# Three chunks of image 1 in the opening instead of eight, and a table of its own for the first step

### What is the reference?

```python
def reference(x, qk_w, qk_b, v_w, v_b, proj_w, proj_b, temperature):      # x: (16, 384, 64, 64) float32
    n = group_norm(x, groups=32, eps=1e-5)                                # no affine part
    v = conv1x1(n, v_w, v_b).reshape(B, 12, 32, 4096)
    qk = conv1x1(mean_2x2(n), qk_w, qk_b).reshape(B, 2, 12, 32, 1024)
    q, k = qk[:, 0], qk[:, 1]
    q = q / max(norm(q, axis=-1), 1e-12)
    k = k / max(norm(k, axis=-1), 1e-12)
    attn = softmax(einsum('bhdn,bhen->bhde', q, k) * temperature, axis=-1)
    out = einsum('bhde,bhen->bhdn', attn, v).reshape(B, 384, 64, 64)
    return x + conv1x1(out, proj_w, proj_b)
```

### Which lines change?

`EARLY` goes from 8 to 3: the opening takes chunks 0 to 2 of image 1 alone. Intake events are now numbered through, from chunk 0 of the next image on (n // 8 is the image, n % 8 the chunk). Step 0 has a table of its own, `catch_up`: chunks 3 to 7 of image 1 in its first eight units, image 1's group statistics and chain from unit 7 on, and the eight chunks of image 2 from unit 7 to unit 23. `first` keeps its 19 slots, with the chain and the three chunks placed anew; the steps from 1 on use `steady`, whose contents stay as they were. The joining of the Gram matrix's diagonal goes with the statistics in every step. Transposes of image 1's chunks 3 to 7 go to the bank bank_f, which the chain uses too, and no longer to the banks of the units; from unit 10 of step 0 on TensorE also waits in the chain until image 2's shift is there.

```diff
@@ -34,7 +34,7 @@
     KQ = 2 * P
     STAGES = 3
     GRAM_PARTS = 5
-    EARLY = 8
+    EARLY = 3
     assert PCH == P and NT == 3 and C % GROUPS == 0 and B % 2 == 0 and NCH == 8
 
     xv = x.rearrange("b (p t) h w -> b p t (h w)", t=NT)
...
@@ -52,24 +52,31 @@
             self.t, self.norms, self.scores, self.logits, self.softmax = t, norms, scores, logits, softmax
             self.proj, self.value, self.splits = proj, value, splits
 
-        def turned(self, u, early=True):
-
-            return sum(v <= u and (early or j >= EARLY) for v, j in self.turns.items())
-
-    steady = Plan(slots=UNITS, pools={0: 0, 3: 1, 6: 2, 9: 3, 10: 4, 14: 5, 17: 6, 20: 7}, shift=3,
-                  squares={4: 0, 7: 1, 9: 2, 14: 3, 15: 4, 19: 5, 20: 6, 22: 7},
-                  turns={5: 0, 7: 1, 9: 2, 12: 3, 14: 4, 17: 5, 20: 6, 22: 7},
-                  grams={8: 0, 9: 1, 12: 2, 15: 3, 16: 4, 20: 5, 22: 6, 23: 7},
-                  stats=23, group=1, split_gram=3, t={6: 0, 9: 1, 10: 2}, norms={7: 0, 10: 1, 11: 2},
+        def turned(self, u):
+
+            return sum(v <= u for v in self.turns)
+
+    steady = Plan(slots=UNITS, pools={0: 8, 3: 9, 6: 10, 9: 11, 10: 12, 14: 13, 17: 14, 20: 15}, shift=3,
+                  squares={4: 8, 7: 9, 9: 10, 14: 11, 15: 12, 19: 13, 20: 14, 22: 15},
+                  turns={5: 8, 7: 9, 9: 10, 12: 11, 14: 12, 17: 13, 20: 14, 22: 15},
+                  grams={8: 8, 9: 9, 12: 10, 15: 11, 16: 12, 20: 13, 22: 14, 23: 15},
+                  stats={23: 2}, group=1, split_gram=3, t={6: 0, 9: 1, 10: 2}, norms={7: 0, 10: 1, 11: 2},
                   scores={10: 0, 11: 1, 12: 2}, logits=15, softmax=17, proj=19,
                   value=21, splits={})
-    first = Plan(slots=19, pools={0: 0, 2: 1, 6: 2, 7: 3, 9: 4, 10: 5, 11: 6, 13: 7}, shift=3,
-                  squares={2: 0, 5: 1, 7: 2, 8: 3, 9: 4, 10: 5, 13: 6, 15: 7},
-                  turns={5: 0, 7: 1, 8: 2, 9: 3, 11: 4, 12: 5, 15: 6, 16: 7},
-                  grams={7: 0, 8: 1, 9: 2, 10: 3, 13: 4, 15: 5, 17: 6, 18: 7},
-                  stats=8, group=0, split_gram=0, t={1: 0, 2: 1, 5: 2}, norms={1: 0, 4: 1, 5: 2},
-                  scores={3: 0, 6: 1, 7: 2}, logits=8, softmax=13, proj=14,
-                  value=16, splits={14: 0, 15: 1})
+    catch_up = Plan(slots=UNITS, pools={0: 3, 1: 4, 2: 5, 3: 6, 4: 7, 7: 8, 11: 9, 12: 10, 15: 11, 16: 12, 17: 13, 19: 14, 20: 15}, shift=10,
+                  squares={1: 3, 2: 4, 3: 5, 4: 6, 5: 7, 10: 8, 11: 9, 13: 10, 14: 11, 16: 12, 18: 13, 20: 14, 22: 15},
+                  turns={2: 3, 3: 4, 4: 5, 5: 6, 6: 7, 14: 8, 15: 9, 16: 10, 17: 11, 18: 12, 20: 13, 21: 14, 22: 15},
+                  grams={3: 3, 4: 4, 5: 5, 6: 6, 7: 7, 15: 8, 16: 9, 17: 10, 19: 11, 20: 12, 21: 13, 22: 14, 23: 15},
+                  stats={7: 1, 22: 2}, group=7, split_gram=7, t={9: 0, 10: 1, 12: 2}, norms={10: 0, 11: 1, 12: 2},
+                  scores={11: 0, 12: 1, 14: 2}, logits=15, softmax=16, proj=20,
+                  value=21, splits={})
+    first = Plan(slots=19, pools={1: 8, 3: 9, 7: 10}, shift=3,
+                  squares={4: 8, 7: 9, 14: 10},
+                  turns={4: 8, 6: 9, 12: 10},
+                  grams={9: 8, 10: 9, 17: 10},
+                  stats={}, group=0, split_gram=0, t={1: 0, 2: 1, 4: 2}, norms={1: 0, 3: 1, 5: 2},
+                  scores={2: 0, 4: 1, 6: 2}, logits=8, softmax=10, proj=12,
+                  value=17, splits={13: 0, 14: 1})
 
     with ExitStack() as ctx:
         def sb(name, shape, dt=F32):
...
@@ -250,13 +257,21 @@
 
             return Step(s.b + n, (s.parity + n) % 2, s.half + (s.parity + n) // 2)
 
-        def owner(s, j):
-
-            return following(s, 1 if j >= EARLY else 2)
-
-        def present(s, j):
-
-            return owner(s, j).b < B
+        def plan_of(s):
+
+            return catch_up if s.b == 0 else steady
+
+        def taken(s, n):
+
+            return following(s, 1 + n // NCH), n % NCH
+
+        def taken_early(n):
+
+            return fixed(n // NCH), n % NCH
+
+        def present(s, n):
+
+            return s.b + 1 + n // NCH < B
 
         def slot(s, j):
             return NCH * s.parity + j
...
@@ -441,18 +456,18 @@
                 nc.tensor.matmul(shift_bank(s), group_avg[:, :], chunk_sum, start=True, stop=True)\
                     .then_inc(shift_done, 1)
 
-            def turn(s, j, u, n):
+            def turn(s, j, u, n, plan):
 
                 pe.wait_ge(centred, NCH * s.b + j + 1)
 
                 bank = turn_bank(s, j)
                 if bank is bank_f:
 
-                    at = {blk: v for v, blk in steady.scores.items()}
+                    at = {blk: v for v, blk in plan.scores.items()}
                     reads = ((-1, m_scaled, NT * n), (at[0], s_read, NT * n + 1), (at[1], s_read, NT * n + 2),
-                             (steady.logits, rows_read, n + 1), (steady.proj, p1_lo_ready, NT * n + 1),
-                             (steady.value, m_scaled, NT * (n + 1)))
-                    previous = max((v for v in steady.turns if v < u), default=-1)
+                             (plan.logits, rows_read, n + 1), (plan.proj, p1_lo_ready, NT * n + 1),
+                             (plan.value, m_scaled, NT * (n + 1)))
+                    previous = max((v for v in plan.turns if v < u), default=-1)
                     for v, read, value in reads:
                         if previous <= v < u:
                             wait_count(pe, read, value)
...
@@ -489,13 +504,13 @@
                 nc.tensor.matmul(gram_b[:, 2 * P:4 * P], h[:, 2 * P:C], both[:, :, 2, :], start=False, stop=final,
                                  skip_group_check=True).then_inc(gram_done, 1)
 
-            def intake(u, plan, owner, n):
-                if u == plan.shift and owner(0).b < B:
-                    shift(owner(0))
-                if u in plan.grams and owner(plan.grams[u]).b < B:
-                    gram(owner(plan.grams[u]), plan.grams[u])
-                if u in plan.turns and owner(plan.turns[u]).b < B:
-                    turn(owner(plan.turns[u]), plan.turns[u], u, n)
+            def intake(u, plan, of, n):
+                if u == plan.shift and of(NCH)[0].b < B:
+                    shift(of(NCH)[0])
+                if u in plan.grams and of(plan.grams[u])[0].b < B:
+                    gram(*of(plan.grams[u]))
+                if u in plan.turns and of(plan.turns[u])[0].b < B:
+                    turn(*of(plan.turns[u]), u, n, plan)
 
             def group_stats(s):
                 pe.wait_ge(stats_ready, s.b + 1)
...
@@ -593,8 +608,11 @@
 
                 def turns(u):
 
-                    return None if s.b == 0 else NCH * s.b + EARLY + plan.turned(u, s.b + 1 < B)
-
+                    return None if s.b == 0 else (
+                        NCH * s.b + (EARLY if s.b == 1 else NCH) + (plan.turned(u) if s.b + 1 < B else 0))
+
+                if s.b == 1 and u >= plan.shift and EARLY < NCH:
+                    pe.wait_ge(shift_ready, s.b + 2)
                 if u == plan.group:
                     group_stats(s)
                 if u in plan.t:
...
@@ -647,7 +665,7 @@
             score_weights(1)
 
             for u in range(first.slots):
-                intake(u, first, lambda j: fixed(1 if j < EARLY else B), 0)
+                intake(u, first, taken_early, 0)
                 if u in first.t:
                     pe.wait_ge(w_lo_ready, NT * (first.t[u] + 1))
                     pe.wait_ge(w_hi_ready, 2 * NT)
...
@@ -661,10 +679,11 @@
                     value_weights()
 
             def step(s):
+                plan = plan_of(s)
                 for u in range(UNITS):
-                    intake(u, steady, lambda j: owner(s, j), s.b + 1)
+                    intake(u, plan, lambda n: taken(s, n), s.b + 1)
                     if s.b + 1 < B:
-                        chain(following(s, 1), u, steady)
+                        chain(following(s, 1), u, plan)
                     unit(s, u)
 
             for b in range(B):
...
@@ -915,11 +935,11 @@
                 nc.vector.tensor_tensor(xT[:, j % 2, C:2 * C], turn_bank(s, j)[:, 0:C], xT[:, j % 2, 0:C].bitcast(F32),
                                         ALU.subtract).then_inc(xT_lo_ready, 1)
 
-            def intake(u, plan, owner):
-                if u == plan.shift - 1 and owner(0).b < B:
-                    take_shift(owner(0))
-                if u in plan.turns and owner(plan.turns[u]).b < B:
-                    xT_low(owner(plan.turns[u]), plan.turns[u])
+            def intake(u, plan, of):
+                if u == plan.shift - 1 and of(NCH)[0].b < B:
+                    take_shift(of(NCH)[0])
+                if u in plan.turns and of(plan.turns[u])[0].b < B:
+                    xT_low(*of(plan.turns[u]))
 
             def partition_stats(s):
                 open_links(s)
...
@@ -1088,7 +1108,7 @@
 
             def chain(s, u, plan):
                 if u == plan.group:
```

(39 more changed lines are left out.)

### Where does the old version spend its time?

The page is one execution under the profiler, slowest core; times in us unless marked ns, Lnnn a source line. Parts: engine busy times, 40 slices in busy tenths (PEclk is TensorE's granted clock), DMA queues, the critical chain, the costliest instruction groups (busy, mean ns, idle before and its releaser), DMA issues.

```text
span 1350.3 us, 20538 instructions
## 1 busy us (share of the span) xinstructions
PE 1313.5 (97%) x7275; PEld 1136.8 (84%) x7275; DVE 1052.3 (78%) x2258; ACT 872.2 (65%) x1385; POOL 235.5 (17%) x152
## 2 busy tenths in 40 slices
PE   5689999999999999999999999999999999999999
PEld 4668888888888888888888888888888888888887
DVE  7987878787987878888787988778888787985632
ACT  6556766757667566765757667566765757666454
POOL 3311212112111112212112211112212112210000
PEclk9879999999999999999999999999999999999999
DMA  9324554544545445553544545444553544542223
GB/s 341 93 81 141 162 169 139 157 163 148 172 155 152 150 148 161 164 169 136 160 163 146 175 154 161 133 154 161 165 169 135 159 164 146 174 154 92 77 103 126
DMA packets 109717, 205.03 MB, mean 152 GB/s; under 512 B 10032, under 2 KB 11184, under 8 KB 109616
## 3 DMA queue, kind: packets, MB, share of 16 engines
q1 hardware_dynamic: 109616, 203.73, 46.8%
HBM read 103.03 MB, written 100.66 MB: 151 GB/s over the span
## 4 chain that ended last, share of the span: by engine, by line
PE 87%; DVE 7%; issue 3%; ACT 2%; DMA 0%; ACTq 0%; DVEq 0%
PE main L414 18%; PE main L416 17%; PE main L415 17%; DVE pooled L894 3%; PE bank_f L543 3%; PE bank_f L467 3%; PE bank_c L414 2%; PE gram_a L481 2%; PE bank_c L416 2%; PE bank_c L415 2%; PE bank_d L414 2%; PE bank_d L416 2%; PE bank_d L415 2%; ACT x_hi L683 2%; PE bank_d L543 1%
## 5 line engine op out<-in xcount | busy, mean ns | idle before, releaser
L692 ACT ACTIVATE staged<-main,small 128x512 f32<-128x512 f32 x384 | 262.8, 688 | 366.9 <-PE main L416 349.7
L414 PE MATMUL main<-x_hi,m_hi 128*128 128x512 f32 x1152 | 470.4, 408 | 0.7 <-DVE m_lo L1078 0.7
L416 PE MATMUL main<-x_hi,m_lo 128*128 128x512 f32 x1152 | 451.0, 392 | 0.0
L415 PE MATMUL main<-x_lo,m_hi 128*128 128x512 f32 x1152 | 450.3, 391 | 0.0
L880 DVE SCALAR_TENSOR_TENSOR x_lo<-xs,small,x_hi 128x1536 fp32r<-128x1536 f32 x128 | 238.4, 1863 | 136.3 <-ACT x_hi L683 136.3
L383 POOL TENSOR_TENSOR pooled_sum<-pooled_sum,pooled 128x384 f32<-128x384 f32 x112 | 194.8, 1739 | 716.8 <-DVE pooled L910 716.7
L416 PEld LDWEIGHTS main<-x_hi,m_lo 128*128 128x128 f32 x1152 | 216.3, 188 | 47.8
L414 PEld LDWEIGHTS main<-x_hi,m_hi 128*128 128x128 f32 x1152 | 217.1, 188 | 39.5 <-DVE m_lo L1078 0.9
L415 PEld LDWEIGHTS main<-x_lo,m_hi 128*128 128x128 f32 x1152 | 217.4, 189 | 38.3
L894 DVE TENSOR_REDUCE pooled<-xs 128x384 f32<-128x1536 f32 x128 | 223.2, 1744 | 26.4 <-DMA xs<-x 26.4
L704 ACT ACTIVATE squares<-xs,small 128x1536 bf16<-128x1536 f32 x128 | 201.1, 1571 | 0.1
(11 more groups left out here) (205 smaller groups left out, 2094.9 us busy)
## 6 DMA issues: line engine op xcount, KB each, us to landing
xs<-x SPq DMA_DIRECT2D x128, 768.0 KB, 5.5
y<-staged SPq DMA_DIRECT2D x384, 256.0 KB, 3.4
xs<-L_conv_qk_w SPq DMA_DIRECT2D x1, 1152.0 KB, 14.1
xs<-L_conv_v_w SPq DMA_DIRECT2D x1, 576.0 KB, 14.4
xs<-L_conv_proj_w SPq DMA_DIRECT2D x1, 576.0 KB, 10.9
small<-L_conv_temperature SPq DMA_DIRECT2D x4, 0.4 KB, 9.1
small<-L_conv_qk_b SPq DMA_DIRECT2D x2, 1.5 KB, 7.2
small<-L_conv_v_b SPq DMA_DIRECT2D x1, 1.5 KB, 5.3
```

The costliest lines, as they stand in the source:

```text
L414: nc.tensor.matmul(dst, lhs[0], rhs[0], start=start, stop=False, skip_group_check=skip)
L415: nc.tensor.matmul(dst, lhs[0], rhs[1], start=False, stop=False, skip_group_check=skip)
L416: return nc.tensor.matmul(dst, lhs[1], rhs[0], start=False, stop=stop, skip_group_check=skip)
L692: nc.scalar.activation(staged[:, u % STAGES, :], main_bank[u % 3][:, :], ACT.Identity, bias=bias[:, NT * s.parity + o:NT * s.parity + o + ...
```

### What were the times without the change?

| | before |
|---|---|
| time, median of 3 runs | 1351.99 us (1351.62 to 1352.62) |
| the profiled execution: its time, its span | 1352.34 us, 1350.3 us |
| TensorE matmul busy | 1313.5 us (97%) |
| TensorE weight load busy | 1136.8 us (84%) |
| VectorE busy | 1052.3 us (78%) |
| ScalarE busy | 872.2 us (65%) |
| GpSimd busy | 235.5 us (17%) |
| chain that ended last | PE 87%, DVE 7%, issue 3%, ACT 2% |
| HBM | 151 GB/s over the span |
| first unit of image 0 starts | 92.3 us |

### What was predicted before the run?

TensorE was taken to bound the kernel from the first unit at 92.3 us on, VectorE the opening before it. Opening gain, chunk cost and stalls summed as 1352.0 - 6.7 + 6.4 + 3.3 = 1355.0 us, range 1349.0 to 1360.0.

### Faster or slower?

Run time went up by 1.3%.

| | before | after |
|---|---|---|
| time, median | 1352.3 us (1351.6 to 1353.9) | 1370.57 us (1370.1 to 1370.7) |
| ratio | | 1.0131 (95% interval 1.0118 to 1.0144), slower by 1.3% |
| span of the profiled execution | 1350.3 us | 1368.6 us |
| first unit's first matmul | 92.3 us | 87.2 us |
| step 0, evacuation of unit 0 to that of the next step's unit 0 | 94.74 to 175.40: 80.7 us | 90.89 to 193.47: 102.6 us |

The change costs 18 us, and all of it lies in step 0. The opening is 5.1 us shorter, step 0 is 21.9 us longer, and behind it the two kernels run alike, within half a microsecond.

A forecast was written before the change was run, and what follows sets the result against it.

The forecast's parts named there:

- The change pays only by what it shortens ahead of the first unit, and is charged in full behind it: Whole kernel: only VectorE work shortened before 92.3 us gains time; work added to TensorE behind it costs its full length.
- The opening gets 6.7 us shorter: Opening, logits to softmax normalisation: without poolings and low halves there 6 us go, another 0.5 to 1 us behind: 6.7 us.
- Five chunks cost 1.29 us each on TensorE: Step 0, TensorE: 0.33 us for a chunk's transposes and about 0.96 us for its Gram products; five cost 6.4 us.
- Stalls of the denser step come to about 3 us: Step 0: VectorE at about 79 busy us of some 89, crowded first units, image 2's shift handshake; estimated 3 us.
- The rival to the other side: Opening loses all 12.7 us of VectorE work, step 0 adds 2 us of stalls: 1348 us; faster by over 0.2%: 0.18.

### Why was the prediction wrong?

The forecast was 1355.0 us (1349 to 1360), slower, by an opening 6.7 us shorter, 6.4 us of TensorE work moved into the full step 0, and 3.3 us of stalls there. It measured 1370.57 us, 18 us over before. Slower was the right direction, but the sum behind it was not: ahead of the first unit it missed by 1.6 us, and behind it, beyond the 6.4 us of the five chunks, step 0 grew by 15.5 us where it had 3.3 us.

**Main cause.** The first step's new table takes image 2's eight chunks late: their transposes go from units 5 to 22 into units 14 to 22, next to image 1's scores, logits and projection, most of them one unit apart and the Gram products mostly one unit behind. TensorE transposes none of image 2 until unit 14, reaches the crowded units, and there the next thing that it needs is a VectorE result that stands behind a serial run of small operations. With this late intake alone (old opening, old chain) the kernel took 1361.96 us, 9.7 us over before. Beginning image 1's chain six units later on top (its logits, softmax and projection stay within a unit of their old places) made it 1366.57 us, 4.6 us more. The five chunks of image 1 in units 0 to 7, less the 5.1 us that the opening gave back, account for the last 4.0 us (step 0 is 102.6 us long with them, against 94.1 us without). So 14 of the 18 us come from moving work that TensorE and VectorE had to do anyway, and the amount of work in step 0 is the smaller part.

**"The change pays only by what it shortens ahead of the first unit, and is charged in full behind it": right.** TensorE is full behind its first unit. That unit starts at 87.2 us instead of 92.3, step 0 is 21.9 us longer, and the rest of the kernel is as long as before.

**"The opening gets 6.7 us shorter": 5.1 us.** The mechanism was right: with fewer poolings between them, VectorE comes sooner from the logits to the softmax's normalisation. The time from the start of the logits' last reduction to the normalisation fell from 8.4 to 2.1 us. The prediction took it that the part ahead of the logits keeps its length, but the logits came 2.2 us later. VectorE's busy time up to them fell by 2.3 us (one pooling), while its waits for TensorE and ScalarE rose from 1.7 to 6.4 us, for example 0.88 us ahead of reading the second score block. TensorE's mean clock in this part was 0.75 against 0.92; how much of the waits comes from that and how much from the new order no run parts. Then 1.3 us of the 5.1 went again, because much of TensorE's first unit ran at half clock: from its first matmul to its evacuation it took 3.7 us instead of 2.4.

**"Five chunks cost 1.29 us each on TensorE": too small where it had stopped.** The Gram products that came behind a stop at 100.77 us took 1.21 us, not 0.96; with its transposes such a chunk takes 1.54 us.

**"Stalls of the denser step come to about 3 us": this step failed, and it carries the miss.** The text says 3 us and the sum takes 3.3 us; the stops alone are 10.4 us. I named consumers in the first units (the group statistics, the first T block, the shift), and the stops up to unit 10 cost only 4.0 us, the chunks' Gram products there included. The other 6.4 us stand behind unit 13, where the prediction named no consumer. I looked at VectorE's load, 79 of 89 us, and took for the rest a share of that. The load decides little here. With image 2's pooling cut to a short copy, VectorE had 12 us less to do in step 0; the stops fell by 1.3 us, the clock was lower, and the step took 102.8 us, against 102.6. With ScalarE's squares of the five chunks cut to 8 elements, it took 102.7 us. (VectorE's load from the five chunks themselves was not cut.) What decides is the order: what VectorE has to finish between the transposes of a chunk and TensorE's next use of them. With the Newton rounds (the refining steps of the inverse square root, 1.8 us) taken out of the run that scales the scores, TensorE's stop behind it fell from 3.0 to 1.3 us, and the kernel took 1365.58 us. With the logits moved two units away, a stop of the same 3.0 us stood ahead of the next Gram products instead and the kernel took 1372.86 us.

VectorE's timeline in the kernel before shows how the old table avoids it (L915 makes a low half, L998 to L1021 are the serial run).

```profile
134.71 0.55 DVE L915 TENSOR_TENSOR xT<-bank_f,xT 128x384 fp32r<-128x384 f32 x1
135.18 0.22 DVE L998 COPY small<-bank_d 128x2 f32<-128x2 f32 x2
...
139.73 0.55 DVE L1021 TENSOR_TENSOR work<-work,small 128x384 f32<-128x384 f32 x1
140.20 0.55 DVE L915 TENSOR_TENSOR xT<-bank_f,xT 128x384 fp32r<-128x384 f32 x1
```

The serial run from 135.18 to 140.20 us is just as long. But a low half stands directly ahead of it and the next directly behind, and TensorE, which has transposed that next chunk at 137.7 us, has two units, another chunk's Gram products and the scores' transposes to do before it wants the half, at 144.4 us. With the late intake alone the transposes are at 134.34 us, the low half comes at 139.75 us behind run and pooling, and TensorE wanted it at 136.9 us: it stopped for 3.46 us. By the Trainium skill, "Trainium Architecture — The Big Picture", section "Inside one NeuronCore", each engine has its own instruction stream, and the engines synchronize only through semaphores. The traces agree: in those 3.46 us VectorE was not idle, but worked through the end of its run and a pooling that stand ahead of the low half in its stream.

**TensorE's clock was left out of the sum behind the first unit.** In the change's trace the granted clock falls to 0.50, the lower of its two levels, behind the 2.6 us stop ahead of the first unit (0.43 us a matmul instead of 0.23, from 88.2 to 91.2 us) and again at the end of the 3.0 us stop ahead of the scores' transposes (149.4 to 152.7 us). In the kernel with late intake alone it is at 0.50 for the 6.8 us from 139.6 us on, at the end of and behind the 3.46 us stop, with 6.04 busy us in it. The Trainium skill, "TensorE: Matmul & The Clock Gate", Part 1, says that the array has these two speeds and that how busy it has recently been chooses between them; the traces agree, with 0.50 only at and behind stops in step 0. So a stop can cost more than its length. With late intake alone 6.8 us of stops made step 0 10.9 us longer, with TensorE's work unchanged.

**The rival to the other side, that all 12.7 us of the five chunks' VectorE work come off the opening and step 0 takes them with 2 us of stalls:** not approached, with 5.1 us and 10.4 us. No run shows how five chunks in units 0 to 7 would do with chain and intake at their old places, since image 1's statistics need these chunks first.

What stays open: which single place of the late table is at fault was read from the trace and not run; and of the 21.9 us that step 0 grew, 6.4 us are chunks at 1.29 us each, 10.4 us stops and, by half of the busy time at 0.50, some 1.8 us half clock (an estimate); the last 3 us or so are none of these. Slower Gram products behind stops are the part of it that I can point to. The late chain without the late intake was not run either.

### What carries over to other kernels?

When one engine is full and the others have slack, the cost of a schedule change is not read from busy shares. For each item that moves, find the small result that the full engine needs next, and count what stands ahead of it in its maker's order, serial runs of tiny operations above all; the full engine needs that much work of its own in between. Work taken out of the early units is also filler lost there. And keep the opening's saving apart from what the first steady step pays: here the opening gave 5 us and step 0 took 22.

### What did the runs show of the hardware?

- The clock can fall at single stops inside a step that is otherwise full, and the length of the stop alone does not decide it. At a stop of 3.46 us, 6.8 us at 0.50 began. One of 1.83 us (with 0.11 us more idle behind it) gives a mean clock of 0.73 in the 6.3 us from its beginning. But one of 1.84 us in the change's kernel, from 158.1 to 159.9 us, left it at 1.00. The views are of busy times by stretch, first in the kernel with the old opening and late chain and intake, then in the change's:

```profile
111.90:118.20 6.30, 4.36 (x21) 4.01 (x21) 5.68 (x19) 5.09 (x10) 0.00 (x0) 0.73 0.67 236
155.00:165.00 10.00, 8.07 (x45) 6.42 (x45) 9.79 (x16) 6.28 (x14) 2.01 (x2) 1.00 0.15 55
```

- The stretches at half clock in the opening did not lie alike in all kernels, though the opening's code is the same in the change and four of its variants, and its end was not alike either: the first unit was evacuated at 88.2 us in one (image 2's pooling cut) and at 90.3 to 91.0 us in the other four. Differences of 2 us between kernels with the same opening are not to be read as an effect of the edit without the step's own length.
